# Second cross attention: the score products of two heads issued together in every second period

## The chip, the cores and the metric

The kernel runs on one core of one Trainium2 chip. The metric is device time in microseconds (us) of one execution. The kernel before took 1728.91 us, the median of three runs (1726.27 to 1729.47).

## What is computed

A Perceiver of two layers on 128 latent rows of width 256. Each layer has a cross attention of the latents to a context of 12544 rows, a self attention and a mixture of experts. The change is in the cross attention of the second layer, which has 16 heads of width 64 and no mask:

```python
xn = (x - mu) * jax.lax.rsqrt(var + EPS) * ln_g + ln_b
q = _split_heads(xn @ Wq)
kv = xn @ Wkv
k = _split_heads(kv[..., :INNER])
v = _split_heads(kv[..., INNER:])
mem = _split_heads(memories @ Wm)
k = jnp.concatenate([k, mem], axis=2)
v = jnp.concatenate([v, mem], axis=2)
dots = jnp.einsum('bhid,bhjd->bhij', q, k) * scale
attn = jax.nn.softmax(dots, axis=-1)
out = jnp.einsum('bhij,bhjd->bhid', attn, v)
```

`memories` is the context. Its 12544 keys serve as values too.

## The kernel before, in words

The code names the two cross attentions `L0` and `L1`, and describes each with an object of class `Cross`. Both go through the context in 14 blocks of 896 keys (7 tiles of 128), and through the 16 heads of each block. One head's turn is a **period**. All five engines walk through the same list of periods, each with its own part of the work, and meet only at semaphores. Nothing schedules them at run time: the order on each engine is that of the code.

In period `h` of a block of `L1`, TensorE (PE) does in this order (`period`, L1456):

- the **scores** of head `h` (`scores`, L1394): four matmuls. Queries and keys are each held as a leading and a trailing fp16 part. Two matmuls of 512 and 384 columns over all 128 rows (L1412) multiply the leading queries with both parts of the keys. Two more over 64 rows each (L1420) add the trailing queries times the leading keys; one uses rows 64 to 127 and has 384 columns, the other rows 0 to 63 and 512 columns. The scores go to the PSUM tensor `ps_s`, in one of two places, by `h % 2`. Before them PE waits until the maximum of head `h - 2`, which used the same place, is taken.
- **natural**: six matmuls of 512 columns (L1372) that make one tile of keys for eight heads, for later use. Periods 5 and 13 have none.
- **probs**: seven transposes (L1323) of one head's softmax weights, as two groups of 4 and 3. Only heads 1, 3, 4, 6, 9, 11, 12 and 14 are turned here, each two periods after its own, so this falls in periods 3, 5, 6, 8, 11, 13, 14 and 0. The other heads' weights are turned by DMA.
- **factors**, in periods 3 and 11: four small transposes (L1502).
- **weighted**, in every odd period: 42 matmuls (L1449) of the weights of two heads with the values, in `ps_o`. In periods 7 and 15 it starts on a part of `ps_o` that must first have been added to the output (L989).

The results of natural, probs and factors go through a **ring** of three PSUM banks (two in `ps_ring`, one in `ps_o`), assigned in the order of the groups: each natural and factors takes one bank, each probs two. `claim` (L1339) makes PE wait before a group until the group three places earlier has been read out of its bank. Two engines read it out, in turn: ScalarE (ACT) makes the leading fp16 part (`leading`, L763), then VectorE (DVE) makes the trailing one (`trailing`, L921) and frees the bank.

DVE does in period `h` of `L1`, in this order: the maximum of head `h` with its copy to SBUF (L948), which waits for the scores and releases their place in `ps_s`; the trailing part of natural; that of probs, or the rescaling (L958) by factors; in periods 6 and 14 the addition to the output (L989). ACT does the exponentials of head `h - 1` (L790) and then the leading parts. GpSimd (POOL) splits the weights of the heads that DMA turns (L698, L700), and the DMAs are issued from SyncE (SP).

The periods repeat after eight: those of heads 8 to 15 have the same groups as those of 0 to 7. Below, such a run of eight is a **half block**; there are 28. Periods are named by their number modulo 8.

Of the kernel before, what the change touches and what calls it, by code (L numbers as in the profile page):

```python
# [12 lines left out]
P = 128  # L13
# [4 lines left out]
BLK = TILES * P  # L18
NBLK = KEYS // BLK
HEADS = 16  # L20
# [157 lines left out]
def perceiver(nc, a, out):  # L178
    ctx = ExitStack()
    with ctx:  # L180
        def sb(name, shape, dt=FP32):
            return ctx.enter_context(nc.sbuf_tensor(name, shape, dt))
# [25 lines left out]
        def stage(name):  # L208

            key = place(name)[0]  # L210
            if key not in stages:
# [23 lines left out]
        kT = sb("kT", [P, 4, BLK], FP16)  # L235
# [3 lines left out]
        q16 = sb("q16", [P, HEADS, 2, P], FP16)  # L239
# [80 lines left out]
        ps_s = ctx.enter_context(nc.psum_tensor("ps_s", [P, 4 * 512], FP32))  # L320
# [9 lines left out]
        L0 = Cross("x0", 16, 512, True, False, sent0, (*way, 0, 0), sem)  # L330
        L1 = Cross("x1", 64, 1024, False, True, sent1, (*way, NBLK * len(sent0), NBLK * 2), sem)
# [4 lines left out]
        kT_half = [expert16[:, i * 8 * BLK:(i + 1) * 8 * BLK].rearrange("p (t h k) -> p t h k", t=TILES, h=8)  # L336
                   for i in range(2)]
# [14 lines left out]
        def whole(L, h):  # L352

            if h % 4 < 2:
                return probs[:, h % 2, 0:BLK]
            return (wide0 if L is L0 else wide1)[h % 2]
# [962 lines left out]
        def _(pe):  # L1319
            def turn(src, dst, n):  # L1320

                for t in range(n):
                    ins = pe.transpose(dst[:, t * P:(t + 1) * P], src[:, t * P:(t + 1) * P], ident[:, :])  # L1323
                return ins
# [12 lines left out]
            RANGES = ((0, SPLIT), (SPLIT, TILES))  # L1337
# [8 lines left out]
            def filled(L, place, ins):  # L1346
                ins.then_inc(L.ring_full[place[0]], 1)

            def out_of_ring(L, places):

                for bank, seq in places:
                    pe.wait_ge(L.ring_free[bank], seq)
# [38 lines left out]
                        ins = pe.transpose(dst[64 * copy:64 * copy + 64, t * P:(t + 1) * P], pair, ident16[:, :])  # L1391
                filled(L, at, ins)

            def scores(L, b, h, kind):  # L1394
                n = h % 2
                x = h // L.heads_per_turn
                if L.crossbar:
                    if h % 8 == 0:
                        pe.wait_ge(L.keys_in[h // 8], 16 * 4 * (b + 1))
                elif h % 2 == 0:  # L1400
                    if h >= 4:
                        out_of_ring(L, [L.at(b, ("keys", x))])
                    elif kind == "first":
                        out_of_ring(L, [L.at_first(("keys", x))])
                    else:
                        out_of_ring(L, [L.at(b - 1, ("keys", x))])

                if h >= 2 or kind != "first":
                    pe.wait_ge(L.negmax, b * HEADS + (h - 1))
                dst = ps_s[:, 1024 * n:1024 * n + BLK]  # L1410
                for t0, t1 in RANGES:
                    ins = pe.matmul(dst[:, t0 * P:t1 * P], q16[:, h, 0, :],  # L1412
                                    kT_half[h // 8][:, t0:t1, h % 8, :] if L.crossbar
                                    else kT[:, x % 4, t0 * P:t1 * P], start=True, stop=not L.crossbar)
                if L.crossbar:

                    for r in (1, 0):
                        t0, t1 = RANGES[r]
                        rows_of = slice(64 * r, 64 * r + 64)
                        ins = pe.matmul(dst[:, t0 * P:t1 * P], q16[rows_of, h, 1, :],  # L1420
                                        kT_half[h // 8][rows_of, t0:t1, h % 8, :], start=False, stop=True)
                ins.then_inc(L.scores, 1)

            def weighted(L, b, m, h, g):

# [30 lines left out]
            def period(L, b, m, h, kind):  # L1456
                groups = L.period(h, kind)
                last_half = not (kind == "first" and h < 8)
                if h < HEADS:
                    scores(L, b, h, kind)  # L1460
                group = L.weighted_at(h)
                if kind == "first" and group is not None and group < 0:
                    group = None
                for g in groups:
                    at = L.at(b, g)
                    if g[0] == "keys":

                        n = g[1] // 4 if g[1] > 1 else 2
                        turn_keys(L, g[1], L.slot(m, n), at, lambda g: L.at(b, g))
                    if g[0] == "probs":  # L1470
                        _, k, r = g
                        t0, t1 = RANGES[r]
                        if r == 0:
                            pe.wait_ge(L.probs, b * HEADS + (h - 1))
                        filled(L, at, turn(whole(L, k)[:, t0 * P:t1 * P], claim(L, at), t1 - t0))
                    if g[0] == "factors":

                        half_groups = HEADS // L.together // 2
                        q = (h // 8 + 1) % 2
                        pe.wait_ge(L.corr, b * 2 + h // 8)  # L1480
                        filled(L, at, per_row(range(q * half_groups, (q + 1) * half_groups), claim(L, at)))

                    if g[0] == "natural":
                        if g[1] == 0 and g[2] in (0, 4):
                            r = g[2] // 4
                            if L.kept:
                                pe.wait_ge(ctxT_in[r], b * 16 + 32)
                            else:

                                out_of_ring(L, [L.at(b, ("context", DC - 1, r))])  # L1490
                        project_keys(L, g[1], g[2], at)
                    if g[0] == "context":
                        if g[1:] == (0, 0):
                            pe.wait_ge(L.ctx_in, b * 16 + 32)
                        context(L, g, at)
                if group is not None:
                    weighted(L, b, m, h, group)
# [92 lines left out]
            for h in range(HEADS):  # L1590
                ins = pe.transpose(ps_s16[:, h * P:(h + 1) * P], qx[:, h * P:(h + 1) * P], ident16[:, :])
# [28 lines left out]
            for g in range(4):  # L1620
                pe.matmul(ps_s[:, g * 512:(g + 1) * 512], qT[:, g // 2, :], kflat[:, g * 512:(g + 1) * 512],
                          start=True, stop=True)
            pe.matmul(ps_ring[:, 0:512], qT[:, 4, :], kflat[:, 2048:2560], start=True,
                      stop=True).then_inc(stage("la.scores"), 1)
# [3 lines left out]
            for h in range(HEADS):  # L1628
                ins = pe.matmul(ps_o[:, h * 16:(h + 1) * 16], wide_b[:, h * P:(h + 1) * P],
                                v_nat[:, h * 16:(h + 1) * 16], start=True, stop=True)  # L1630
            ins.then_inc(stage("la.pv"), 1)
            after(pe, "la.lat.exps")
            for h in range(8):
                ins = pe.transpose(ps_s[0:64, h * P:(h + 1) * P], lat_s[:, h * 64:(h + 1) * 64], ident[:, :])
            ins.then_inc(stage("la.lturned"), 1)
            after(pe, "la.lturned.sb")
            for h in range(8):
                ins = pe.matmul(ps_o[:, 512 + h * 16:512 + (h + 1) * 16], wide_a[0:64, h * P:(h + 1) * P],
                                gv_nat[:, h * 16:(h + 1) * 16], start=True, stop=True)
# [5 lines left out]
                      stop=True).then_inc(stage("la.rproj"), 1)  # L1645
# [18 lines left out]
            for t in range(8):  # L1664
                cut = slice(t * P, (t + 1) * P)
                project(ps_s[:, t * P:(t + 1) * P], lambda c: WQ1[:, c, cut], lambda c: xT[:, c, :])
                ins = project(ps_s[:, 1024 + t * P:1024 + (t + 1) * P], lambda c: WKV1[:, c, cut],
                              lambda c: xT[:, c, :])
            ins.then_inc(stage("x1.qkT"), 1)
            for g in range(2):  # L1670
                ins = project(ps_o[:, g * 512:(g + 1) * 512], lambda c: xT[:, c, :],
                              lambda c: WKV1[:, c, 1024 + g * 512:1024 + (g + 1) * 512])
            for g in range(2):
                ins = project(ps_ring[:, g * 512:(g + 1) * 512], lambda c: xT[:, c, :],
                              lambda c: WQ1[:, c, g * 512:(g + 1) * 512])
# [4 lines left out]
            for t in range(8):  # L1680
                for c in range(2):
                    n = c * 8 + t
                    ins = pe.matmul(ps_s[:, n * P:(n + 1) * P], qT[64 * c:64 * c + 64, t, :],
                                    k_self[64 * c:64 * c + 64, t, :], start=True, stop=True)
# [5 lines left out]
            for h in range(HEADS):  # L1690
                row0 = 64 * (h % 2)
                ins = pe.matmul(ps_o[row0:row0 + 64, (h // 2) * P:(h // 2 + 1) * P], v_self[:, h * 64:(h + 1) * 64],
                                wide_b[:, h * P:(h + 1) * P], start=True, stop=True)
            ins.then_inc(stage("x1.self_pv"), 1)
            after(pe, "x1.qx")
            for i in range(2 * HEADS):
                ins = pe.transpose(ps_s16[:, i * P:(i + 1) * P], qx[:, i * P:(i + 1) * P], ident16[:, :])
# [13 lines left out]
            for i, w in enumerate((la_wq, la_wk, la_wv, la_wout)):  # L1711
                for c in range(DC):
                    for e in range(DC):
                        col = i * 512 + c * D + e * P
                        ins = pe.transpose(ps_s[:, col:col + P], w[:, e, c * P:(c + 1) * P], ident[:, :])
# [10 lines left out]
            for g in range(4):  # L1726
                e = g // 2
                ins = pe.matmul(ps_s[:, g * 512:(g + 1) * 512], sp_z[:, D + e * P:D + (e + 1) * P],
                                kflat[:, g * 512:(g + 1) * 512], start=True, stop=True)
            ins.then_inc(stage("l1.scores"), 1)  # L1730
            after(pe, "l1.causal")
            for h in range(HEADS):
                ins = pe.matmul(ps_o[:, h * 17:(h + 1) * 17], wide_a[:, h * P:(h + 1) * P], v_ext[:, h, :],
                                start=True, stop=True)
# [32 lines left out]
```

## Time and profile before

| | |
|---|---|
| median of three runs | 1728.91 us |
| the profiled execution's own time | 1726.66 us |
| span of its core, first to last instruction | 1723.9 us |
| granted TensorE clock over the span | 0.953 |
| PE busy (matmuls) | 1493.3 us, 87% |
| DVE, ACT, POOL busy | 1195.1, 1048.3, 789.3 us |
| first and last scores of the second cross attention start at | 830.7 and 1539.4 us |

The profile is one execution. Times in its rows are us from the span's start. An engine's busy time is a share of the whole span, over stages with different limits. A matmul's recorded length includes its way through the array, so that matmuls that follow each other overlap in the rows; what one costs is read from the start of one row to the start of the next.

### The profile page before, as it was taken

Reading aid. Unit: us, or ns where it says so; the run is one execution under the profiler, and the core shown is the slowest. Engines: PE = TensorE matmul, PEld = TensorE weight load, DVE = VectorE, ACT = ScalarE, POOL = GpSimd, SP = SyncE. Lnnn points to the kernel's source line nnn. Section 1 sums busy time; section 2 is a strip of 40 time slices with the busy share of each in tenths; the row PEclk is TensorE's granted clock in tenths of the full one; section 3 lists DMA queues with packets and bytes.
Section 4 is the critical chain, followed back from the end, with each engine's and each line's share of the span. In section 5 each row is a group of like instructions: output and inputs, shape, how many; then the busy total and the mean of one; then the engine's idle time right before and its main releaser. Section 6 shows DMA issues by size and latency. Waiting matters only on the chain.

```text
span 1723.9 us, 43087 instructions
## 1 busy us (share of the span) xinstructions
PE 1493.3 (87%) x17105; PEld 969.0 (56%) x17105; DVE 1195.1 (69%) x2623; ACT 1048.3 (61%) x2111; POOL 789.3 (46%) x746
## 2 busy tenths in 40 slices
PE   4898898999898854785899999999999999984899
PEld 2565665666566543674455555555555555553798
DVE  3688888888888855435677777777777777765333
ACT  1787887788888840341566666666666666661365
POOL 2677787778787840000344444444444444450000
PEclk9999999999999976798999999999999999997799
DMA  6667877786778672450898799888889899872496
GB/s 205 129 162 162 169 165 162 163 174 171 166 172 169 142 186 104 143 175 1 167 166 159 152 160 170 156 167 157 150 164 170 160 162 156 154 122 95 146 316 225
DMA packets 736251, 275.59 MB, mean 160 GB/s; under 512 B 667482, under 2 KB 725556, under 8 KB 735796
## 3 DMA queue, kind: packets, MB, share of 16 engines
q1 hardware_dynamic: 736052, 272.85, 73.1%
q8 instruction: 136, 2.23, 0.5%
q14 instruction: 63, 0.52, 0.1%
HBM read 92.83 MB, written 12.98 MB: 61 GB/s over the span
## 4 chain that ended last, share of the span: by engine, by line
PE 53%; DVE 16%; ACT 11%; issue 10%; DMA 6%; POOL 3%; SPq 1%; DVEq 0%; POOLq 0%; ACTq 0%
PE ps_ring L1372 12%; PE ps_o L1449 10%; PE ps_s L1412 5%; PE ps_o L1578 5%; DMA probsT<-expert_w 5%; DVE probsT L921 4%; PE ps_s L1420 3%; PE ps_s L1550 3%; DVE vals L921 3%; PE ps_s L1329 2%; ACT vals L763 2%; PE ps_ring L1323 2%; PE ps_o L1372 2%; ACT kT L790 2%; POOL expert_w L700 2%
## 5 line engine op out<-in xcount | busy, mean ns | idle before, releaser
L1372 PE MATMUL ps_ring<-w,ctxT 128*128 128x512 f16 (+1 forms) x1848 | 363.7, 333 | 21.9 <-DVE kT L935 8.1
L948 DVE CUSTOM_DVE_ANT_0 masked_s<-ps_s,pad,neg 128x896 f32<-128x896 f32 x224 | 256.8, 1147 | 78.0 <-issue 55.0
L1372 PEld LDWEIGHTS ps_ring<-w,ctxT 128*128 128x128 f16 x1848 | 160.9, 98 | 177.3 <-issue 26.7
L698 POOL CAST expert_w<-probs 128x896 f16<-128x896 f32 x112 | 104.2, 930 | 326.1 <-ACT probs L790 326.1
L763 ACT ACTIVATE vals<-ps_ring 128x256 f16<-128x256 f32 (+1 forms) x254 | 121.0, 476 | 196.8 <-PE ps_ring L1372 163.9
L790 ACT ACTIVATE probs<-masked_s,neg 128x896 f32<-128x896 f32 x224 | 233.8, 1044 | 5.2 <-DVE neg L948 4.7
L700 POOL TENSOR_TENSOR expert_w<-probs,expert_w 128x896 f16<-128x896 f32 x112 | 211.7, 1891 | 9.1
L921 DVE SCALAR_TENSOR_TENSOR vals<-ps_ring,vals 128x256 f16<-128x256 f32 (+1 forms) x254 | 137.4, 541 | 93.6 <-ACT vals L763 92.6
L1449 PE MATMUL ps_o<-probsT,vals 128*32 128x128 f16 (+1 forms) x6328 | 161.6, 224 | 32.9 <-DMA probsT<-expert_w 22.7
L1449 PEld LDWEIGHTS ps_o<-probsT,vals 128*32 128x32 f16 (+1 forms) x6328 | 140.1, 105 | 66.0 <-issue 59.6
L921 DVE SCALAR_TENSOR_TENSOR probsT<-ps_ring,probsT 128x384 f16<-128x384 f32 (+1 forms) x224 | 135.7, 616 | 10.0 <-ACT probsT L763 9.2
L790 ACT ACTIVATE expert_w<-masked_s,neg 128x896 f32<-128x896 f32 x112 | 116.5, 1040 | 24.2 <-DVE neg L948 24.2
L790 ACT ACTIVATE kT<-masked_s,neg 128x896 f32<-128x896 f32 x112 | 117.0, 1044 | 21.5 <-DVE neg L948 21.5
L1412 PE MATMUL ps_s<-kT,q 128*128 128x512 f16 x448 | 124.6, 361 | 0.9 <-DVE neg L948 0.5
L1412 PE MATMUL ps_s<-expert_w,q 128*128 128x512 f16 x448 | 122.5, 355 | 0.5 <-DMA expert_w<-vals 0.5
L763 ACT ACTIVATE probsT<-ps_ring 128x384 f16<-128x384 f32 (+1 forms) x224 | 118.3, 543 | 4.8 <-PE ps_ring L1323 4.8
L700 POOL TENSOR_TENSOR expert_w<-expert_w 128x896 f16<-128x896 f32 x56 | 105.9, 1892 | 4.5
L921 DVE SCALAR_TENSOR_TENSOR probsT<-ps_o,probsT 128x512 f16<-128x512 f32 (+1 forms) x168 | 103.5, 616 | 3.2 <-ACT probsT L763 2.0
L698 POOL CAST mask_add<-probs 128x896 f16<-128x896 f32 x28 | 26.0, 930 | 170.9 <-ACT probs L790 170.9
L948 DVE CUSTOM_DVE_ANT_0 masked_s<-ps_s,mask_raw,neg 128x896 f32<-128x896 f32 x80 | 91.5, 1147 | 11.7 <-issue 10.9
L948 DVE CUSTOM_DVE_ANT_0 masked_s<-ps_s,mask_add,neg 128x896 f32<-128x896 f32 x80 | 91.2, 1147 | 9.0 <-issue 8.1
L1578 PE MATMUL ps_o<-expert_w,q 128*128 128x256 f32 x384 | 90.1, 389 | 5.5 <-ACT q L852 4.4
(348 smaller groups left out, 2860.4 us busy)
## 6 DMA issues: line engine op xcount, KB each, us to landing
expert_w<-in_L_ffn_W_dram SPq DMA_DIRECT2D x32, 1024.0 KB, 5.9
third<-in_ctx_dram SPq DMA_DIRECT2D x14, 896.0 KB, 6.7
kept_ctxT<-ctxT SPq DMA_DIRECT2D x14, 896.0 KB, 8.6
expert_w<-in_L_ffn_W_in_dram SPq DMA_DIRECT2D x8, 1024.0 KB, 6.0
expert_w<-in_L_ffn_W_out_dram SPq DMA_DIRECT2D x8, 1024.0 KB, 5.7
ctxT<-kept_ctxT SPq DMA_DIRECT2D x14, 512.0 KB, 4.9
ctxT<-kept_ctxT SPq DMA_DIRECT2D x14, 384.0 KB, 3.9
probsT<-expert_w SPq DMA_TRANSPOSE x168, 3.6
```

The source lines that it names most:

```text
L698: pool.tensor_copy(hi, whole(L, h)).then_inc(L.lead, 1)
L700: pool.tensor_tensor(lo, whole(L, h), hi, ALU.subtract).then_inc(L.split, 1)
L763: act.activation(dst, src, ACT.Copy, scale=scale).then_inc(L.high, 1)
L790: act.activation(whole(L, k), masked_s[:, k % 2, :], ACT.Exp, bias=neg[:, m if h >= 0 else (m + 2) % 3, k:k + 1], scale=-1.0, accum_out=ro ...
L921: dve.scalar_tensor_tensor(out=dst, in0=src, scalar=scale, in1=lead, op0=ALU.mult, op1=ALU.subtract).then_inc(L.ring_free[bank], 1)
L948: dve.tensor_tensor_reduce(masked_s[:, n, :], ps_s[:, 1024 * n:1024 * n + BLK], added, 1.0 if L.masked else -1.0, neg[:, (m + 2) % 3, h:h ...
L1372: ins = pe.matmul(dst, ctxT[:, x, c, t * P:(t + 1) * P], w16[:, c, y, half * w:(half + 1) * w], start=i == 0, stop=i == len(passes) - 1 an ...
L1412: ins = pe.matmul(dst[:, t0 * P:t1 * P], q16[:, h, 0, :], kT_half[h // 8][:, t0:t1, h % 8, :] if L.crossbar else kT[:, x % 4, t0 * P:t1 * ...
L1420: ins = pe.matmul(dst[:, t0 * P:t1 * P], q16[rows_of, h, 1, :], kT_half[h // 8][rows_of, t0:t1, h % 8, :], start=False, stop=True)
L1449: ins = pe.matmul(ps_o[k * L.width:(k + 1) * L.width, start:start + P], stationary(L, L.slot(m, half), t, head, v), probsT[:, head % L.slo ...
L1550: ins = pe.matmul(dst, w1_pairs[e % 2][:, c, y, cols], x_pair[:, x, c, :], start=i == 0, stop=i == len(passes) - 1)
L1578: ins = pe.matmul(ps_o[:, (n % 2) * 512:(n % 2) * 512 + D], hT[:, n % 2, m, :], wout[:, e % 2, m, :], start=m == 0, stop=m == HT - 1)
```

## The change

`scores` now serves `L0` alone, with the instructions that it had. For `L1` there is `scores_of_two`, called in even periods only. It issues eight matmuls: the two over all rows of head `h`, the wait for the maximum of head `h - 1`, the two over all rows of head `h + 1`, then the two over 64 rows of head `h`, and the two over 64 rows of head `h + 1`. The scores of a head are announced after its own second matmul over 64 rows. Odd periods of `L1` have no scores. Everything else stands as it did.

```diff
-            def scores(L, b, h, kind):
+            def scores(b, h, kind):
...
-                if L.crossbar:
-
+                ins.then_inc(L0.scores, 1)
+
+            def scores_of_two(b, first, kind):
+
+                if first % 8 == 0:
+                    pe.wait_ge(L1.keys_in[first // 8], 16 * 4 * (b + 1))
+                two = (first, first + 1)
+                keys = lambda h, rows_of, t0, t1: kT_half[h // 8][rows_of, t0:t1, h % 8, :]
+                for h in two:
+                    if h >= 2 or kind != "first":
+                        pe.wait_ge(L1.negmax, b * HEADS + (h - 1))
+                    for t0, t1 in RANGES:
+                        pe.matmul(ps_s[:, 1024 * (h % 2) + t0 * P:1024 * (h % 2) + t1 * P], q16[:, h, 0, :],
+                                  keys(h, slice(0, P), t0, t1), start=True, stop=False)
+                for h in two:
                     for r in (1, 0):
                         t0, t1 = RANGES[r]
                         rows_of = slice(64 * r, 64 * r + 64)
-                        ins = pe.matmul(dst[:, t0 * P:t1 * P], q16[rows_of, h, 1, :],
-                                        kT_half[h // 8][rows_of, t0:t1, h % 8, :], start=False, stop=True)
-                ins.then_inc(L.scores, 1)
+                        ins = pe.matmul(ps_s[:, 1024 * (h % 2) + t0 * P:1024 * (h % 2) + t1 * P], q16[rows_of, h, 1, :],
+                                        keys(h, rows_of, t0, t1), start=False, stop=True)
+                    ins.then_inc(L1.scores, 1)
...
-                if h < HEADS:
-                    scores(L, b, h, kind)
+                if h < HEADS and L is L0:
+                    scores(b, h, kind)
+                if h < HEADS and L is L1 and h % 2 == 0:
+                    scores_of_two(b, h, kind)
```

The instructions of DVE, ACT, POOL and SP stand in the same order as before. Two places show how PE's order moves.

PE in `L1`, periods 0 and 1, before. Scores are L1412 and L1420, natural is L1372, probs L1323:

```order
L1412 MATMUL ps_s<-expert_w,q 128x512
L1412 MATMUL ps_s<-expert_w,q 128x384
L1420 MATMUL ps_s<-expert_w,q 128x384
L1420 MATMUL ps_s<-expert_w,q 128x512
L1372 MATMUL ps_ring<-w,ctxT 128x512 x6
L1323 MATMUL ps_o<-ident,kT 128x128 x4
L1323 MATMUL ps_ring<-ident,kT 128x128 x3
L1412 MATMUL ps_s<-expert_w,q 128x512
L1412 MATMUL ps_s<-expert_w,q 128x384
L1420 MATMUL ps_s<-expert_w,q 128x384
L1420 MATMUL ps_s<-expert_w,q 128x512
L1372 MATMUL ps_ring<-w,ctxT 128x512 x6
```

The same two periods now (the lines 1422 and 1428 are the matmuls over all and over 64 rows):

```order
L1422 MATMUL ps_s<-expert_w,q 128x512
L1422 MATMUL ps_s<-expert_w,q 128x384
L1422 MATMUL ps_s<-expert_w,q 128x512
L1422 MATMUL ps_s<-expert_w,q 128x384
L1428 MATMUL ps_s<-expert_w,q 128x384
L1428 MATMUL ps_s<-expert_w,q 128x512
L1428 MATMUL ps_s<-expert_w,q 128x384
L1428 MATMUL ps_s<-expert_w,q 128x512
L1372 MATMUL ps_ring<-w,ctxT 128x512 x6
L1323 MATMUL ps_o<-ident,kT 128x128 x4
L1323 MATMUL ps_ring<-ident,kT 128x128 x3
L1372 MATMUL ps_ring<-w,ctxT 128x512 x6
```

The scores of the odd head have left their place between probs and the second natural. These two naturals are three ring groups apart, so they use the same bank. Periods 6 and 7 look the same.

PE in `L1`, periods 2 and 3, from the natural of period 2 on, before:

```order
L1372 MATMUL ps_ring<-w,ctxT 128x512 x6
L1412 MATMUL ps_s<-expert_w,q 128x512
L1412 MATMUL ps_s<-expert_w,q 128x384
L1420 MATMUL ps_s<-expert_w,q 128x384
L1420 MATMUL ps_s<-expert_w,q 128x512
L1372 MATMUL ps_o<-w,ctxT 128x512 x6
L1323 MATMUL ps_ring<-ident,probs 128x128 x7
L1502 MATMUL ps_o<-ident,factors 128x128 x4
L1449 MATMUL ps_o<-probsT,vals 64x128 x42
```

and now (L1457 was L1449, L1512 was L1502):

```order
L1372 MATMUL ps_ring<-w,ctxT 128x512 x6
L1372 MATMUL ps_o<-w,ctxT 128x512 x6
L1323 MATMUL ps_ring<-ident,probs 128x128 x7
L1512 MATMUL ps_o<-ident,factors 128x128 x4
L1457 MATMUL ps_o<-probsT,vals 64x128 x42
```

The two naturals stand back to back. The factors use the bank of the second.

## Rows read from the trace of the kernel before

**Rows 1.** The page: the span, and the busy time of each engine
```profile
span 1723.9 us, 43087 instructions
PE 1493.3 (87%) x17105; PEld 969.0 (56%) x17105; DVE 1195.1 (69%) x2623; ACT 1048.3 (61%) x2111; POOL 789.3 (46%) x746
```

**Rows 2.** Windows: 26 half blocks; busy per engine, granted clock, DMA share, GB/s
```profile
core 0: us, PE busy (x) PEld busy (x) DVE busy (x) ACT busy (x) POOL busy (x), PEclk, DMA share, GB/s
851.97:1527.14 675.17, 647.48 (x7122) 362.69 (x7123) 498.69 (x1066) 430.21 (x831) 307.30 (x287) 1.00 0.88 160
```

**Rows 3.** Waits of PE's matmuls and weight loads in 831 to 1540: total, times, longest
```profile
PE ps_o L1449 <- DVE O L989: 8.5, 26, 1.5
...
PEld ps_s L1420 <- issue: 83.1, 224, 0.4
```

**Rows 4.** Timeline of PE, one half block, from period 4 to period 3
```profile
start us, us, engine line op out<-in xcount [idle before <-releaser]
...
1203.66 0.55 PE L1412 MATMUL ps_s<-expert_w,q 128*128 128x512 f16 x2
...
1208.77 0.55 PE L1412 MATMUL ps_s<-expert_w,q 128*128 128x512 f16 x2
...
1212.46 1.47 PE L1372 MATMUL ps_ring<-w,ctxT 128*128 128x512 f16 x6
1214.21 1.36 PE L1449 MATMUL ps_o<-probsT,third 128*64 128x128 f16 x42 [0.28 <-DVE O L989]
1215.51 0.55 PE L1412 MATMUL ps_s<-expert_w,q 128*128 128x512 f16 x2
1215.99 0.39 PE L1420 MATMUL ps_s<-expert_w,q 64*128 64x384 f16 x2
1216.31 1.47 PE L1372 MATMUL ps_ring<-w,ctxT 128*128 128x512 f16 x6
1217.62 0.60 PE L1323 MATMUL ps_o<-ident,kT 128*128 128x128 f32 x4
...
1218.38 0.54 PE L1412 MATMUL ps_s<-expert_w,q 128*128 128x512 f16 x2
...
1219.20 1.47 PE L1372 MATMUL ps_ring<-w,ctxT 128*128 128x512 f16 x6
1220.60 1.36 PE L1449 MATMUL ps_o<-probsT,third 128*64 128x128 f16 x42
1221.89 0.55 PE L1412 MATMUL ps_s<-expert_w,q 128*128 128x512 f16 x2
...
1227.77 0.63 PE L1502 MATMUL ps_ring<-ident,factors 128*128 128x128 f32 x4 [0.74 <-DVE vals L921]
...
1229.62 0.55 PE L1412 MATMUL ps_s<-expert_w,q 128*128 128x512 f16 x2
```

**Rows 5.** Timeline of DVE, the same half block
```profile
1206.60 0.69 DVE L921 SCALAR_TENSOR_TENSOR vals<-ps_ring,vals 128x512 f16<-128x512 f32 x1 [0.87 <-ACT vals L763]
1207.22 1.15 DVE L948 CUSTOM_DVE_ANT_0 masked_s<-ps_s,pad,neg 128x896 f32<-128x896 f32 x1
...
1208.29 0.69 DVE L921 SCALAR_TENSOR_TENSOR probsT<-ps_ring,probsT 128x512 f16<-128x512 f32 x1
...
1211.72 0.69 DVE L921 SCALAR_TENSOR_TENSOR vals<-ps_ring,vals 128x512 f16<-128x512 f32 x1 [0.87 <-ACT vals L763]
...
1213.39 0.68 DVE L989 TENSOR_TENSOR O<-O,ps_o 128x512 f32<-128x512 f32 x1
...
1218.45 0.69 DVE L921 SCALAR_TENSOR_TENSOR vals<-ps_ring,vals 128x512 f16<-128x512 f32 x1 [0.87 <-ACT vals L763]
...
1226.94 0.69 DVE L921 SCALAR_TENSOR_TENSOR vals<-ps_ring,vals 128x512 f16<-128x512 f32 x1 [0.33 <-ACT vals L763]
```

**Rows 6.** Timeline of ACT, period 0 of the same half block
```profile
1217.82 0.60 ACT L763 ACTIVATE vals<-ps_ring 128x512 f16<-128x512 f32 x1 [1.39 <-PE ps_ring L1372]
```

**Rows 7.** The page, part 5: the weight loads of natural
```profile
L1372 PEld LDWEIGHTS ps_ring<-w,ctxT 128*128 128x128 f16 x1848 | 160.9, 98 | 177.3 <-issue 26.7
```

More of the change, by code:

```diff
@@ L1392, in turn_keys @@
                 filled(L, at, ins)
-            def scores(L, b, h, kind):
+            def scores(b, h, kind):
                 n = h % 2
-                x = h // L.heads_per_turn
-                if L.crossbar:
-                    if h % 8 == 0:
-                        pe.wait_ge(L.keys_in[h // 8], 16 * 4 * (b + 1))
-                elif h % 2 == 0:
+                x = h // L0.heads_per_turn
+                if h % 2 == 0:
                     if h >= 4:
-                        out_of_ring(L, [L.at(b, ("keys", x))])
+                        out_of_ring(L0, [L0.at(b, ("keys", x))])
@@ L1403, in scores @@
                     elif kind == "first":
-                        out_of_ring(L, [L.at_first(("keys", x))])
+                        out_of_ring(L0, [L0.at_first(("keys", x))])
                     else:
-                        out_of_ring(L, [L.at(b - 1, ("keys", x))])
+                        out_of_ring(L0, [L0.at(b - 1, ("keys", x))])
                 if h >= 2 or kind != "first":
-                    pe.wait_ge(L.negmax, b * HEADS + (h - 1))
-                dst = ps_s[:, 1024 * n:1024 * n + BLK]
+                    pe.wait_ge(L0.negmax, b * HEADS + (h - 1))
@@ L1411, in scores @@
                 for t0, t1 in RANGES:
[L1412 to L1415, printed above, removed]
+                    ins = pe.matmul(ps_s[:, 1024 * n + t0 * P:1024 * n + t1 * P], q16[:, h, 0, :],
+                                    kT[:, x % 4, t0 * P:t1 * P], start=True, stop=True)
```

## The prediction

> **What bounds the kernel now.** I read four views in this order. The page [rows 1] names PE as the busiest engine, 87% of the span, but over stages of different kinds. So the next view is the stage that the change touches: the stretch of 26 half blocks from 851.97 to 1527.14 us [rows 2]. It takes 675.17 us, 25.97 us per half block, with PE busy for 647.48 us of it and the clock granted in full throughout. DVE has 498.69 us of work there and ACT 430.21 us: room on average, which says nothing yet of a given moment. The waits [rows 3] say what PE loses: 83.1 us before the products over 64 rows (224 times 0.37 us, "issue": no semaphore), and little to other engines (8.5 us to DVE's additions, in 26 places). The timelines [rows 4, 5] then give one half block to 0.01 us: PE waits visibly in two places, before factors (0.74 us, for DVE's read of natural) and before weighted in period 7 (0.28 us, for DVE's addition). Everywhere else PE sets the pace.
>
> But one row shows how thin this is. In period 0, DVE starts on the natural at 1218.45 and needs 0.69 us, so the bank is free at 1219.14 [rows 5]. PE starts the next natural, three ring groups on and so in the same bank, at 1219.20 [rows 4]. Period 7 is alike: free at 1212.41, next natural at 1212.46. The scores of the odd head, which the change takes out from just there, are what fills the time of this round trip.
>
> **What a pair of scores costs.** All durations are from start to start.
> - A matmul of 512 columns takes 0.218 us (six from 1216.31 to 1217.62 [rows 4]), one of 384 columns three quarters of it, 0.16. The two together: 0.38.
> - From the first product over all rows to the first over 64 rows are 0.48 us (1215.51 to 1215.99), 0.10 more than the 0.38. From there to natural are 0.32 us, 0.10 more than 512 columns, since the product of 384 runs beside it. So each change between the two kinds costs 0.10 us, and one head's scores 0.80 us.
> - Two heads before: 1.60 us. Now: 0.38 + 0.38 + 0.10 + 0.22 + 0.22 + 0.10 = 1.40 us. **The change saves PE 0.20 us a pair**, 112 times: 22 us if PE were the bound everywhere.
>
> Nothing is added elsewhere: the streams of the other engines and the first cross attention's matmuls are the same. No DMA moves. The maximum of the even head can start 0.38 us later in its period; it lies ahead of DVE's wait for natural, idle for 0.87 us [rows 5], which covers it.
>
> **The round trip of a ring bank.** From the end of natural's six matmuls: ACT starts at +0.20 (1217.62 to 1217.82 [rows 4, 6]), DVE at +0.83 (1218.45), the bank is free at +1.52, and PE starts 0.06 us later (1219.14 to 1219.20). PE needs 1.58 us of other work between. Before it had 0.76 (probs, 1217.62 to 1218.38) + 0.82 (scores) = 1.58. Now it has 0.76.
>
> **The walk through a half block.** Times are from the start of each pair's scores; "nat" is 1.31 us, and natural starts at 1.40 instead of 0.80 (0.60 later, because both heads' scores are ahead of it).
> - Periods 4 and 5, before 5.11 us (1203.66 to 1208.77). No two groups compete for a bank: the 0.20 us are gained. 4.91, **-0.20**.
> - Periods 6 and 7, before 6.74 us (1208.77 to 1215.51). The end is set by DVE's chain: natural, both probs, addition (from 1211.72 to 1213.39 [rows 5]), then weighted at 1214.21. All of it starts from natural of period 6 and so comes 0.60 us later. The odd head's scores also need the maximum of period 5: in the new order DVE reads natural at 1.40 + 1.31 + 0.83 = 3.54 of the pair ahead, takes the maximum from 3.54 + 0.62 = 4.16 (1206.60 to 1207.22) to 5.31, 0.40 us into this pair; PE wants it at 0.38 and gets it at 0.46 to 0.5. So 0.70 us later in all: 7.44, **+0.70**. The bank of the first natural (free at 4.33) delays the second too, but weighted waits longer still.
> - Periods 0 and 1, before 6.38 us (1215.51 to 1221.89). Natural 1.40 to 2.71, its bank free at 4.23; probs end at 3.47; the second natural starts at 4.29, not 3.47: a **new wait of 0.82 us**. Weighted 1.40 us later (1219.20 to 1220.60), end 1.29 after that: 6.98, **+0.60**.
> - Periods 2 and 3, before 7.73 us (1221.89 to 1229.62). Naturals 1.40 to 4.02, without scores between. DVE reads the first at 3.54, then takes the waiting maximum from 4.16, free for the next after 1.07 (1207.22 to 1208.29), and reads the second at 5.23 to 5.92. Factors need that bank: 0.14 later (1226.94 + 0.69 to 1227.77), 6.06 instead of 5.88, **+0.18**. PE now reaches factors 0.20 sooner, at 4.78, so the old wait grows at both ends.
>
> **Sum** for a half block: -0.20 + 0.70 + 0.60 + 0.18 = +1.28 us; times 26 is 33.3 us. The first half block, where weighted is mostly missing, I take as even; the last two have no naturals to speak of, so their pairs gain 0.20 each: -1.2. Together **+32 us**. The profiled execution took 1726.66 us, 2.3 under the median of the three runs but within their range, so its sum is 1758.7 us. I give 1760 for a median, 1.8% more. About 0.2% of the time (3.5 us) is what a measurement of this kernel can tell from no change.
>
> **Two costs without a row.** No place in the trace has a second pair of products over 64 rows right behind a first. Bounds: it runs as densely as natural does (0.22 us, taken, since the weight load of 0.098 us is hidden in each of natural's 0.218 us [rows 7]), or it pays the 0.32 of a first one; then three of four pairs are later by another 0.10, and the fourth gains less: 26 x 0.4 = 10 us more, 1770 (rival 3). The delay from a free bank to PE's start is 0.05 to 0.14 by the rows: 2 us more at most.
>
> **Rivals.**
> 1. *PE is the bound and the round trip doesn't matter* (faster). All 112 pairs gain 0.20 us: 1726.7 - 22 = 1705. For it: PE is busy for 96% of the stretch. Against: bank free and next start lie 0.06 us apart, twice in a half block. It decides if ACT and DVE can return a bank within 0.76 us of natural's end; their work alone is 0.60 + 0.69 us [rows 5, 6]. It needs my reading of which bank natural claims to be wrong. Chance 0.07. The Trainium skill ("TensorEngine Tiling (Array Packing)", "Tiling Modes") has the rule behind it, that changing the tiling mode drains the array; the trace agrees, with 0.10 us a change. The same page ("Performance Considerations") has the one that speaks against it: tiling speeds up TensorE but not the reading of PSUM. By that rule the time goes up, and the 1219.14 beside the 1219.20 is this case.
> 2. *Only part of the waits comes*. If the one of periods 0 and 1 fails to appear: 26 x 0.82 = 21 us less, 1738. Against: its chain has no slack in the rows. 0.10.
> 3. *The second pair of 64-row products does not run as densely as natural.* At 0.10 more a pair, 1770, chance 0.10. If the change in kind is not saved at all, two heads' scores still take 1.60 us and natural starts 0.80 later: 0, +0.90, +0.80, +0.38 for the four pairs, 26 x 2.1 = 54 us, 1781, chance 0.06. Against both: the weight load of 0.098 us fits into 0.22. A rule of the Trainium skill ("TensorE: Matmul & The Clock Gate", "Part 3: Packing small matmuls") leads here: a weight load overlaps running matmuls only if it goes to other rows of the array, and the second pair uses the rows of the first. By it the time would be near 1770. The trace disagrees for products over all rows, whose loads [rows 7] run beside matmuls on the same rows.
> 4. *Nothing changes on balance* (1727): gains and waits cancel. This asks for two of the waits to be halved. 0.03.
> 5. *The clock falls*, as more of PE's time is wait. Against: it stayed at 1.00 through 26 factors waits [rows 2, 4], and no new wait is much longer. It would add 5 us or so and lies within the forecast's own range.
>
> **How the numbers follow.** The forecast, 1760 with its own range 1752 to 1767, has 0.64; rivals 1 to 4 have 0.07, 0.10, 0.16 and 0.03. The range 1738 to 1774 holds the forecast, rival 2 and the milder form of rival 3; it leaves out 0.16. Slower by over 0.2% is the forecast with rivals 2 and 3: 0.90. Faster is rival 1 with a little of 4: 0.08; the same 0.02.
>
> **What would show it.** In the timeline after: natural 1.40 us behind the first scores of a pair; a gap of 0.8 us before natural in period 1, released by DVE's L921; factors 6.06 us after the pair's start; weighted in period 7 released by L989, 7.44 us per pair; half blocks of 27.25 us; the "issue" waits before products over 64 rows 112 times instead of 224. Half blocks of 25.2 us would be rival 1. I am wrong in the mechanism if natural in period 1 shows no wait.

## The result and the profile after

The changed kernel takes **1769.9 us** (median of four runs, 1769.57 to 1773.3) against 1728.41 us for the kernel before: a ratio of 1.0246, 95% interval [1.0228, 1.0264]. It is slower, by 41.5 us.

The page of its profiled execution (1770.08 us; before: [rows 1]):

```profile
span 1768.4 us, 43087 instructions
PE 1483.1 (84%) x17105; PEld 965.2 (55%) x17105; DVE 1193.5 (67%) x2623; ACT 1047.3 (59%) x2111; POOL 790.0 (45%) x746
```

The same instructions, and PE busy for 10 us less, in a span that is 44.5 us longer. The windows view of the part ahead of the second cross attention's first scores, of that stage, and of the rest, before:

```profile
0.00:830.67 830.67, 668.34 (x8377) 463.22 (x8378) 592.72 (x1377) 516.92 (x1057) 458.79 (x438) 0.93 0.65 154
830.67:1539.90 709.23, 679.55 (x7438) 379.83 (x7438) 527.19 (x1129) 456.05 (x881) 324.53 (x300) 1.00 0.88 160
1539.90:1724.00 184.10, 145.37 (x1292) 125.90 (x1291) 75.19 (x118) 75.28 (x174) 5.98 (x9) 0.87 0.56 189
```

and after:

```profile
0.00:832.47 832.47, 671.71 (x8378) 465.06 (x8378) 593.26 (x1377) 517.34 (x1057) 459.12 (x438) 0.93 0.65 153
832.47:1583.40 750.93, 665.84 (x7432) 374.45 (x7432) 523.25 (x1126) 452.58 (x877) 324.30 (x299) 1.00 0.84 150
1583.40:1769.00 185.60, 145.53 (x1300) 125.67 (x1296) 77.02 (x121) 77.38 (x178) 6.57 (x9) 0.88 0.56 189
```

The stage itself grew by 41.7 us (709.23 to 750.93), with PE busy for 13.7 us less in it, and the clock stayed at 1.00 (the column behind the five engines). That is 41.7 of the 44.5 us; the other 2.8 us are in stages whose instructions are the same in both kernels, and no run here shows a cause for them.

The waits of PE in the stage, in total, times and longest (before: [rows 3]):

```profile
PE ps_ring L1372 <- DVE vals L921: 23.6, 35, 1.4
PE ps_o L1512 <- DVE vals L921: 13.2, 9, 1.5
PE ps_ring L1512 <- DVE vals L921: 11.8, 8, 1.5
PE ps_ring L1372 <- DVE third L921: 11.7, 18, 0.7
PE ps_o L1457 <- DVE O L989: 9.2, 26, 2.2
...
PEld ps_s L1428 <- issue: 41.1, 111, 0.4
```

The only wait of natural for a natural's bank in the same list before:

```profile
PE ps_ring L1372 <- DVE vals L921: 0.7, 1, 0.7
```

Natural (L1372) waited once for `vals` before, and now 53 times for `vals` and `third`, 35.3 us in sum: the new wait. ("vals" and "third" are the places that hold the naturals' results.) Factors (L1512) wait up to 1.5 us each instead of 0.7. The "issue" waits before the products over 64 rows halved, 83.1 to 41.1 us, in 111 places instead of 224: that part of the change does what it says.

The timeline of PE over one half block; compare with [rows 4]:

```profile
1240.80 0.93 PE L1422 MATMUL ps_s<-expert_w,q 128*128 128x512 f16 x4
1241.66 0.61 PE L1428 MATMUL ps_s<-expert_w,q 64*128 64x384 f16 x4
1242.20 1.47 PE L1372 MATMUL ps_ring<-w,ctxT 128*128 128x512 f16 x6
1243.50 0.60 PE L1323 MATMUL ps_o<-ident,kT 128*128 128x128 f32 x4
...
1245.08 1.47 PE L1372 MATMUL ps_ring<-w,ctxT 128*128 128x512 f16 x6 [0.65 <-DVE vals L921]
...
1247.78 0.93 PE L1422 MATMUL ps_s<-expert_w,q 128*128 128x512 f16 x4
...
1254.17 0.63 PE L1512 MATMUL ps_ring<-ident,factors 128*128 128x128 f32 x4 [1.47 <-DVE vals L921]
...
1256.03 0.93 PE L1422 MATMUL ps_s<-expert_w,q 128*128 128x512 f16 x4
...
1260.89 1.06 PE L1422 MATMUL ps_s<-expert_w,q 128*128 128x512 f16 x4
...
1267.04 1.36 PE L1457 MATMUL ps_o<-probsT,vals 128*64 128x128 f16 x42 [0.28 <-DVE O L989]
```

VectorE's read of the first natural, in the same half block:

```profile
1244.33 0.69 DVE L921 SCALAR_TENSOR_TENSOR vals<-ps_ring,vals 128x512 f16<-128x512 f32 x1 [1.08 <-ACT vals L763]
```

It ends at 1245.02, and PE starts the second natural at 1245.08. The bank was free 1.52 us after the first natural's matmuls (1243.50 to 1245.02), as before the change.

Read from PE's rows, from the start of one pair's scores to the next (the last pair by the next half block, whose scores start at 1268.34):

| pair of periods | before | forecast | after |
|---|---|---|---|
| 0, 1 | 6.38 | 6.98 | 6.98 (1240.80 to 1247.78) |
| 2, 3 | 7.73 | 7.91 | 8.25 (1247.78 to 1256.03) |
| 4, 5 | 5.11 | 4.91 | 4.86 (1256.03 to 1260.89) |
| 6, 7 | 6.74 | 7.44 | 7.45 (1260.89 to 1268.34) |
| half block | 25.97 | 27.25 | 27.54 |

Three of four pairs are within 0.05 us of the forecast. The pair with factors took 0.34 us more than forecast.

### The profile page after: what moved, and what is told of

Its sections match the earlier page's. It is cut to its first block, busy times and chain, and to the rows that moved or that the text cites. A ratio compares the mean times of both kernels' runs of the same rounds, so it can differ in the third digit from the quotient of the medians.

```text
span 1768.4 us, 43087 instructions
## 1 busy us (share of the span) xinstructions
PE 1483.1 (84%) x17105; PEld 965.2 (55%) x17105; DVE 1193.5 (67%) x2623; ACT 1047.3 (59%) x2111; POOL 790.0 (45%) x746
## 3 DMA queue, kind: packets, MB, share of 16 engines
q8 instruction: 137, 2.24, 0.5%
## 4 chain that ended last, share of the span: by engine, by line
PE 52%; DVE 16%; ACT 11%; issue 11%; DMA 6%; POOL 3%; SPq 0%; DVEq 0%; POOLq 0%; ACTq 0%
PE ps_ring L1372 12%; PE ps_o L1457 10%; PE ps_s L1422 5%; PE ps_o L1588 5%; DMA probsT<-expert_w 5%; DVE probsT L921 4%; DVE vals L921 3%; PE ps_s L1428 3%; PE ps_s L1560 3%; ACT vals L763 3%; PE ps_s L1329 2%; PE ps_o L1372 2%; ACT kT L790 2%; POOL expert_w L700 2%; DVE O L989 1%
## 5 line engine op out<-in xcount | busy, mean ns | idle before, releaser
L1372 PE MATMUL ps_ring<-w,ctxT 128*128 128x512 f16 (+1 forms) x1848 | 363.9, 334 | 56.0 <-DVE vals L921 29.3
L1372 PEld LDWEIGHTS ps_ring<-w,ctxT 128*128 128x128 f16 x1848 | 162.2, 98 | 230.2 <-issue 42.6
L1457 PE MATMUL ps_o<-probsT,vals 128*32 128x128 f16 (+1 forms) x6328 | 162.4, 225 | 34.0 <-DMA probsT<-expert_w 23.6
L1457 PEld LDWEIGHTS ps_o<-probsT,vals 128*32 128x32 f16 (+1 forms) x6328 | 140.8, 106 | 67.1 <-issue 60.8
L1422 PE MATMUL ps_s<-expert_w,q 128*128 128x512 f16 x448 | 108.0, 356 | 2.3 <-DVE neg L948 2.2
L763 ACT ACTIVATE probsT<-ps_o 128x512 f16<-128x512 f32 (+1 forms) x168 | 91.3, 544 | 4.0 <-PE ps_o L1323 3.8
```

The source lines that it names most:

```text
L763: act.activation(dst, src, ACT.Copy, scale=scale).then_inc(L.high, 1)
L1372: ins = pe.matmul(dst, ctxT[:, x, c, t * P:(t + 1) * P], w16[:, c, y, half * w:(half + 1) * w], start=i == 0, stop=i == len(passes) - 1 an ...
L1422: pe.matmul(ps_s[:, 1024 * (h % 2) + t0 * P:1024 * (h % 2) + t1 * P], q16[:, h, 0, :], keys(h, slice(0, P), t0, t1), start=True, stop=False)
L1457: ins = pe.matmul(ps_o[k * L.width:(k + 1) * L.width, start:start + P], stationary(L, L.slot(m, half), t, head, v), probsT[:, head % L.slo ...
```

## The experiments

Each ratio is to the kernel before, on the same chip. Half blocks are read as above, from start to start of scores; in this stage they repeat to 0.01 us where nothing waits for a DMA, so they tell more than a whole run does. e1 to e4 ran on one chip, e5 to e7 on a second and e8 on a third, so between these groups ratios are compared and not times. Each experiment is given by its difference from the kernel that it names.

**e1, the place without the order.** The changed kernel, but each head's four products stay together:

```diff
-                if h < HEADS and L is L1 and h % 2 == 0:
-                    scores_of_two(b, h, kind)
+                if h < HEADS and L is L1:
+                    for heads in heads_at(h, kind):
+                        scores_of(b, heads, kind)
...
+            def heads_at(h, kind):
+                return [(h,), (h + 1,)] if h % 2 == 0 else []
```

`scores_of(b, heads, kind)`, here and in e2, e4 and e6 to e8, issues for the heads that it is given first all products over all rows, then all over 64 rows; with one head its instructions are those of before. `heads_at` says which heads a period issues, and how they are grouped; the diffs of e2 and e4 are its body.

> The even period issues the scores of both heads, but each head's four products in the old order, so that the change between products over all and over 64 rows comes as often as before the change. Theory A (what costs time is the place: the odd head's scores no longer fill the round trip of a ring bank): slower than the change itself, since natural starts 0.80 us late instead of 0.60 in each even period; the four pairs of a half block stand at +0.8, +0.7, 0 and +0.9 us against before, near 28.4 us per half block, in all 1785 to 1795 us. Rival B (what costs time is the new order of the products, for example a second pair of 64-row products behind a first): back to about 1728 us.

Measured: 1790.69 us, ratio 1.0376 [1.0348, 1.0403]. Half blocks of 28.27 us. PE's timeline of periods 0 and 1:

```profile
1187.28 0.55 PE L1421 MATMUL ps_s<-expert_w,q 128*128 128x512 f16 x2
...
1188.89 1.47 PE L1372 MATMUL ps_ring<-w,ctxT 128*128 128x512 f16 x6
...
1191.78 1.47 PE L1372 MATMUL ps_ring<-w,ctxT 128*128 128x512 f16 x6 [0.65 <-DVE third L921]
...
1194.47 0.55 PE L1421 MATMUL ps_s<-expert_w,q 128*128 128x512 f16 x2
```

Natural starts at 1.61 us, and the same wait of 0.65 us stands before the second one; the pair takes 7.19 us. With the old order of the products and the new place of the heads the kernel is slower than the change. So the loss is from the place, and the new order gives back part of it: 28.27 - 27.54 = 0.73 us a half block (0.80 by the forecast's 0.20 a pair).

**e2, the order where nothing competes for a bank.** The kernel before, with heads 4 and 5 (modulo 8) alone issued together:

```diff
+                if h % 8 == 4:
+                    return [(h, h + 1)]
+                return [] if h % 8 == 5 else [(h,)]
```

> Only the heads of periods 4 and 5 (modulo 8) are issued together in the new order, all others as before the change. No ring bank is reused within this pair of periods. Theory A: each of the 28 pairs gains the 0.25 us that it shows in the changed kernel (5.11 to 4.86 us), no new wait before the next natural: 7 us less than before, about 1721 us. Rival B (the new order costs by itself, 41.5 us over 112 pairs): about 10 us more, 1739 us.

Measured: 1721.31 us, ratio 0.9962 [0.9938, 0.9985], so faster than before. Half blocks of 25.71 us instead of 25.97. The saving of 0.25 us per pair is real where the odd head's scores weren't covering a round trip.

**e3, ScalarE's queue in periods 2 and 3.** The changed kernel, with one activation (L810 before) issued later in `L1`:

```diff
+                late = L is L1 and h % 8 == 3 and not (kind == "first" and h == 3)
+                if late and not any(g[0] == "natural" for g in groups):
+                    correction(L, b, h)
...
                         natural(L, L.slot(m, half + 2 * following), half, t, L.at(b, g))
-                if h % 8 == 2 and not (kind == "first" and h == 2):
+                        if late:
+                            correction(L, b, h)
+                if L is L0 and h % 8 == 2 and not (kind == "first" and h == 2):
```

`correction` is the activation of L810, in period 3 behind natural's leading part instead of in period 2. In the last half block, where period 3 has no natural, it stands ahead of probs.

> The changed kernel, with one move on ScalarE: the exponential of the shift (L810 before, 0.62 us) comes in period 3 after the leading part of natural instead of in period 2 before the exponential of the head. Theory A2 (my sum missed 0.33 us in periods 2 and 3 because this instruction stands in ScalarE's queue ahead of the leading part of the second natural): factors start 6.06 us after the pair's first product instead of 6.39, half blocks of 27.2 instead of 27.55 us, 9 us less than the change, about 1761 us. Rival B2 (the factors are late because VectorE reaches the second natural late, behind the maximum): no change, 1770 us.

Measured: 1757.95 us, ratio 1.0195 [1.0162, 1.0229]. First ScalarE in the changed kernel, in the pair whose scores start at 1247.78:

```profile
1250.68 0.60 ACT L763 ACTIVATE vals<-ps_o 128x512 f16<-128x512 f32 x1 [2.35 <-PE ps_o L1372]
1251.18 0.62 ACT L810 ACTIVATE factors<-shift 128x512 f32<-128x512 f32 x1
1251.69 1.03 ACT L790 ACTIVATE kT<-masked_s,neg 128x896 f32<-128x896 f32 x1
...
1252.72 0.58 ACT L763 ACTIVATE vals<-ps_ring 128x512 f16<-128x512 f32 x1
```

The leading part of the second natural starts at 4.94 us of the pair, since two activations stand ahead of it without a gap. VectorE, which follows it, starts at 5.56 (1253.34) and factors at 6.39 (1254.17). Then e3, in the pair that starts at 1194.53, ScalarE:

```profile
1197.93 1.03 ACT L790 ACTIVATE kT<-masked_s,neg 128x896 f32<-128x896 f32 x1
...
1198.96 0.59 ACT L763 ACTIVATE third<-ps_ring 128x512 f16<-128x512 f32 x1
1199.43 0.63 ACT L796 ACTIVATE factors<-shift 128x512 f32<-128x512 f32 x1
```

VectorE (line 955 is the maximum, 928 the trailing part):

```profile
1198.68 1.15 DVE L955 CUSTOM_DVE_ANT_0 masked_s<-ps_s,pad,neg 128x896 f32<-128x896 f32 x1
...
1199.75 0.69 DVE L928 SCALAR_TENSOR_TENSOR third<-ps_ring,third 128x512 f16<-128x512 f32 x1
```

and PE:

```profile
1200.59 0.63 PE L1519 MATMUL ps_ring<-ident,factors 128*128 128x128 f32 x4 [1.13 <-DVE third L928]
```

ScalarE starts at 4.43 us, VectorE at 5.22, right behind the maximum, and factors at 6.06: the numbers that the forecast had given for the changed kernel (5.23 and 6.06). Half blocks of 27.20 us. The stage does not gain all of it: it takes 745.4 us against 750.9, 5.5 us less where 25 x 0.34 = 8.5 was due. The other 3 us are in the last 16 heads (41.6 us from their first scores to the last pair's, against 38.6), in two places:

```profile
1565.64 1.72 PE L1464 MATMUL ps_o<-probsT,third 128*64 128x128 f16 x42 [2.24 <-DVE O L996]
...
1577.30 0.66 PE L1519 MATMUL ps_ring<-ident,factors 128*128 128x128 f32 x4 [1.67 <-ACT factors L796]
```

From 1565.6 to 1569.0 the granted clock was 0.63, and the work from 1565.64 took 1.5 us longer than in the changed kernel, which had the same wait of 2.24 us there and kept its clock at 1.00. And the last factors wait for the moved activation itself: their pair takes 7.10 us instead of 5.22.

**e4, the same pairing from the odd period.** Heads 1 and 2, 3 and 4, ... 15 and the next block's 0:

```diff
+                if h % 2 == 0:
+                    return [(0,)] if h == 0 and kind == "first" else []
+                return [(h,)] if h == HEADS - 1 and kind == "final" else [(h, h + 1)]
```

> The same pairing of products, but the pairs are an odd head and the next even one, issued in the odd period (heads 1 and 2, 3 and 4, up to 15 and head 0 of the next block); even periods have no scores, and head 0 of the first block and head 15 of the last stand alone. Now 1.4 us of scores stand between the two naturals that share a bank. Theory A: every pair gains 0.20 to 0.25 us and no new ring wait appears, the wait of 0.28 us before weighted in period 7 goes too: half blocks of 24.6 to 25.0 us instead of 25.97, in all 1692 to 1702 us. If the keys of the next block land too late for head 0, a wait on them appears in period 15 and takes part of it back. Rival B (the new order costs by itself): 1740 us or more.

Measured: 1708.32 us, ratio 0.9886 [0.9855, 0.9918]: faster than before, though by less than expected. Of the half blocks, counted from the pair of heads 7 and 8 or 15 and 0, those that start with heads 15 and 0 take 24.7 us, as expected, but for two (24.9 and 25.2). Those that start with heads 7 and 8 take 24.8 to 26.2 us, and one 28.4. A row of PE's waits in the stage shows why:

```profile
PE ps_s L1421 <- DMA expert_w<-vals: 7.1, 9, 1.9
```

These are the keys of heads 8 to 15, which PE now wants a period earlier, for head 8 beside head 7. In the half block of 28.4 us the longest of these waits is followed by slower matmuls:

```profile
1000.25 0.55 PE L1421 MATMUL ps_s<-expert_w,q 128*128 128x512 f16 x2 [1.87 <-DMA expert_w<-vals]
...
1001.27 2.50 PE L1372 MATMUL ps_ring<-w,ctxT 128*128 128x512 f16 x6
1003.70 1.95 PE L1461 MATMUL ps_o<-probsT,vals 128*64 128x128 f16 x42
```

The granted clock from 1001.27 to 1005.58 was 0.60. Natural and weighted took these 4.31 us instead of the usual 2.70, so the wait cost 2.0 us and the clock another 1.6.

**e5, other work in the same gap.** The changed kernel, with weighted ahead of natural in periods 1 and 9:

```diff
+                early = L is L1 and h % 8 == 1
+                if group is not None and early:
+                    weighted(L, b, m, h, group)
                 for g in groups:
...
-                if group is not None:
+                if group is not None and not early:
                     weighted(L, b, m, h, group)
```

> The changed kernel, with one swap on TensorE: in periods 1 and 9 the 42 matmuls of weighted (1.29 us, no ring bank) come ahead of natural. Theory A (the wait of 0.82 us before natural in period 1 is the round trip of its bank, so any other work in that place hides it): natural waits for nothing, periods 0 and 1 take about 6.3 us instead of 6.98, half blocks 26.85 instead of 27.55 us, about 19 us less than the change, 1751 us. Rival C (natural waits there for something else that is late, as a load or the maximum of the odd head): the wait only moves, 1770 us.

Measured: 1751.03 us, ratio 1.0157 [1.0122, 1.0192]. PE in periods 0 and 1, from 1224.63:

```profile
1226.04 1.47 PE L1372 MATMUL ps_ring<-w,ctxT 128*128 128x512 f16 x6
...
1228.20 1.36 PE L1457 MATMUL ps_o<-probsT,third 128*64 128x128 f16 x42
1229.50 1.47 PE L1372 MATMUL ps_ring<-w,ctxT 128*128 128x512 f16 x6
1230.80 0.76 PE L1422 MATMUL ps_s<-expert_w,q 128*128 128x512 f16 x3
```

No wait before the second natural; the pair takes 6.17 us instead of 6.98, the half block 26.72 instead of 27.54. That is the 0.82 us of the forecast's new wait. The run shows that other work in the gap hides the wait. It can't by itself tell the bank from another input that is late by less than the 1.29 us of weighted. The code and the rows can: natural waits in `claim` for its bank (and for tiles 0 and 4 on the context's DMA), and the read that frees the bank ends 0.06 us before PE starts, as shown above.

**e6, without the wait on the keys.** As e4, but heads 7 and 8 each in its own period.

> As the run with pairs from odd periods, but heads 7 and 8 are issued apart, each at its own period, because the wait on the keys of heads 8 to 15 appeared there. Theory: the wait (16 us in sum on weight loads) goes, the two changes between kinds of products come back once a block (0.25 us): half blocks 24.75 and 25.0 us, no wait on the DMA of the keys, 7 to 10 us less than the run before it, about 1700 us. Rival: the DMA of the keys is late for head 0 as well once PE is faster, and the time stays at 1708 us.

Measured: 1705.57 us, ratio 0.9893 [0.9863, 0.9923]. The keys are gone from the list of the waits of PE's matmuls in the stage, for head 0 too; its weight loads still wait for them in 4 places, 1.6 us in all. But a block takes 24.74 + 25.31 = 50.05 us, not 49.75: with head 7 in its old place the old wait of weighted in period 7 for the addition is back, in 13 places, 4.9 us. The ratios of e4 and e6 overlap, so between the two nothing is shown.

**e7, the old wait of factors.** The kernel of e6, and in periods 3 and 11 weighted before factors:

```diff
                 if group is not None:
                     weighted(L, b, m, h, group)
+                for g in groups:
+                    if g[0] == "factors" and L is L1:
+                        turn_factors(L, b, h, L.at(b, g))
```

> The kernel of e6, and in periods 3 and 11 weighted ahead of factors, so that its 1.29 us fill the old wait of factors (0.74 us in the rows, 0.9 us from start to start) for the bank of natural. Theory A (the same round trip is behind this wait): the wait goes, 0.8 us less per half block, half blocks of 24.0 to 24.2 us, about 21 us less than e6, 1679 us. Rival: VectorE's rescaling comes later and holds up the maximum of the next head, so that the next pair waits as long: 1700 us.

Measured: 1690.49 us, ratio 0.98 [0.9771, 0.983]. A block takes 49.01 us instead of 50.05, 0.52 us per half block where 0.8 was expected. From the scores of heads 3 and 4 to those of 5 and 6, the stretch with factors in it, PE needs 6.63 us instead of 7.52, 0.89 less. But 0.36 us come back behind it, as a wait inside the next pair of scores, whose two heads now start 0.74 us apart instead of 0.38. VectorE and PE in such a place:

```profile
1181.12 0.69 DVE L958 TENSOR_TENSOR O<-O,ps_o 128x512 f32<-128x512 f32 x1 [0.26 <-PE ps_o L1522]
1181.73 1.15 DVE L948 CUSTOM_DVE_ANT_0 masked_s<-ps_s,pad,neg 128x896 f32<-128x896 f32 x1
...
1182.95 0.55 PE L1421 MATMUL ps_s<-expert_w,q 128*128 128x512 f16 x2 [0.19 <-DVE neg L948]
```

The second head's products wait for the maximum, which stands on VectorE behind the rescaling (L958), which waits for the later factors. The rival was partly right.

**e8, VectorE's rescaling a period later.** The kernel of e7, with `rescale` behind the maximum of period 4:

```diff
                 if h < HEADS:
                     maximum(L, b, m, h, kind)
+                if L is L1 and h % 8 == 4 and not (kind == "first" and h == 4):
+                    rescale(L, b, h - 1)
```

> The kernel of e7, with VectorE's rescaling (L958, 0.69 us) moved from the end of period 3 to period 4, behind the maximum of head 4. In e7 the second head of the pair (5, 6) waited 0.35 us for that maximum, which stood behind the rescaling in VectorE's queue (0.73 us between the two heads' first products instead of 0.38). Theory: this wait goes, 0.35 us less per half block, 9 us less than e7, about 1682 us, a ratio of 0.974 to 0.976 to the kernel before. Rival: VectorE's next operation is late instead (natural of period 4), and the time stays at 1690 us.

Measured: 1688.11 us, ratio 0.976 [0.9729, 0.9792], the lowest of all kernels here. The wait inside the pair is gone (its two heads start 0.38 us apart again). In most blocks 0.1 to 0.9 us, once 1.5, are lost at the pair of heads 15 and 0 instead, where e7 loses time in four blocks; in six of them PE's matmuls are listed as waiting for the keys of the next block (3.9 us). That e8 is faster than e7 isn't shown by the runs, whose ratios overlap; the stage, from first to last scores, went from 675.4 to 668.2 us.

## Why the prediction was right, and where it missed

The forecast was 1760 us with a range of 1738 to 1774, and 0.9 on slower. The measured 1769.9 lies inside, on the slower side, 10 us above the forecast. It lies outside the narrower range that the prediction gave the forecast itself, 1752 to 1767. By the number alone the milder form of rival 3, 1770, did better; the rows decide against it.

- **What bounds the stage**: right. PE set the pace, but with its next bank ready only 0.06 us before it was wanted. e1 and e5 show it from both sides: the wait comes with the place of the heads alone, and goes with other work in the gap.
- **The saving of 0.20 us per pair**: right in kind. Natural starts at 1.40 us (1240.80 to 1242.20), so the second pair of 64-row products runs as densely as assumed, and both forms of rival 3 are out: with 0.10 more it would start at 1.50, with nothing saved at 1.60. The rule of the Trainium skill beside it ("TensorE: Matmul & The Clock Gate", "Part 3: Packing small matmuls") would have a weight load wait for matmuls on its rows; the trace shows no such cost here. The time came near the 1770 that the prediction gave for it, but by other terms, listed below. The pair (4, 5) gained 0.25, in the changed kernel and in e2. The 0.05 beyond the forecast is in four transposes of probs, which now follow natural and not scores: 0.44 us (1258.73 to 1259.17), before 0.49 (1206.57 to 1207.06).
- **Periods 0 and 1**: right, to 0.01 us, and e5 gives the 0.82 us back. Rival 2 is out.
- **Periods 6 and 7**: right, to 0.01 us. The wait inside the pair, for the maximum, can be seen in the first row of products (1.06 us instead of 0.93), and the rest came with VectorE's chain.
- **Periods 2 and 3**: this is the step that failed. The forecast had VectorE read the second natural at 5.23 us, right behind the maximum, and so factors at 6.06. It is 5.56 and 6.39. The walk had followed VectorE's queue and not ScalarE's. Before, PE and ScalarE stood like this in the pair that starts at 1221.89:

```profile
1222.70 1.47 PE L1372 MATMUL ps_o<-w,ctxT 128*128 128x512 f16 x6
...
1224.80 1.47 PE L1372 MATMUL ps_ring<-w,ctxT 128*128 128x512 f16 x6
...
1226.31 0.60 ACT L763 ACTIVATE vals<-ps_ring 128x512 f16<-128x512 f32 x1
```

The two naturals were parted by scores and began 2.1 us apart. ScalarE needs 2.04 us from one leading part to the next, with the activation of the shift and an exponential in between (1250.68 to 1252.72), so it was back just in time for the second. Now the naturals begin 1.3 us apart, and the second leading part starts at 4.94 us, 0.74 us later than 0.20 behind its natural (1251.78), where ScalarE starts when it is free. e3 moves the activation, and both forecast numbers appear. Size: 0.33 to 0.34 us a half block, 8.5 us in all, most of the 10 us between forecast and result. Mechanism and place were as forecast; the term was mis-sized, 0.18 us for 0.52.
- **The count and the edges**: the steady stretch is 25 half blocks and not 26. The window in [rows 2] was cut to 26 times 25.97 us, and its end is no start of a half block. That is 1.3 us too much, and the other three pairs together another 1.0 (0.04 a half block). The first half block, taken as even, lost 1.4 us (832.47 to 855.18 is 22.71 us, before 21.30), and the last two together lost 0.9 instead of gaining 1.2. So 32 + 8.5 - 1.3 - 1.0 + 1.4 + 2.1 = 41.7 us, what the stage grew by. That the last four of these errors add up to only 1.2 us is luck.
- **Rival 1** (1705 us) and **rival 4** are out: the half blocks take 27.54 us, and not 25.2 or 26. What rival 1 rests on is there all the same, 0.10 us for each change between the two kinds of products. The Trainium skill ("TensorEngine Tiling (Array Packing)", "Tiling Modes") has the rule that changing the tiling mode drains TensorE; the trace agrees as far as that cost goes. What decided is that the round trip of a bank stayed at 1.52 us while PE got to the next natural sooner, in 53 waits. The same page of the Trainium skill ("Performance Considerations") says that tiling speeds up TensorE and not the reading of PSUM, and the trace agrees.
- **Rival 5**, the clock: 1.00 throughout the stage of the changed kernel.

## What to carry to other kernels

Before work is moved on the bounding engine, ask what the moved piece was hiding. Here 0.8 us of scores stood in a bank's round trip of 1.58 us, and the list of waits had next to nothing there because of it; two rows side by side (bank free, next use) told it in advance. Pairing the same products one period later kept the gap filled and turned +2.5% into -1.1%. And a round trip goes through every queue on its way: walk each engine's, with all that stands in it, not only the one that comes last.

## What the runs showed of the hardware that was not expected

A lower clock behind some waits and not behind others. In e4 a wait of 1.87 us was followed by a stretch at a granted clock of 0.60. Weight loads of natural stood 0.43 us apart in it instead of 0.22, which is the lower of the clock's two levels, 1.2 instead of 2.4 GHz. The same run's other waits on the keys, up to 1.3 us, were not followed by one. A wait of 2.24 us before weighted, near the end of the stage, was followed by such a stretch in e3 (0.63) and not in the changed kernel (1.00). No run here shows what decides it.

Two small things of TensorE: a second pair of products over 64 rows, on the same rows as the first, follows it without a gap (four of them from 1241.66 to 1242.20, 0.54 us, of which 0.10 is the change back to all rows); and the change between the two kinds of products costs the same 0.10 us whether one head's or two heads' products stand between.
